# The normalisation before the nearest-match convolution, one half of the images at a time

## The edit

For this one normalisation (number 2, in `APART`) VectorE and ScalarE take the first half through all steps, from its sum to its last multiply, and then the second half. ScalarE's copy of a half from PSUM to XT (for the residual) comes between its square and its root instead of after both roots. TensorE's 12 filling products ahead of both spreads become 1 ahead of the first and 3 ahead of the second, the latter in bank 5. The arguments `between` and `meanwhile` are not used in this call.

```diff
@@ -43,6 +43,7 @@
 TURNED_BY_ACT = 2
 NORM_BANKS = ((0, 7), (0, 3), (0, 1), (0, 5), (5, 3), (0, 5), (0, 1), (0, 5))
 FAR = 2.0 ** 100
+APART = (2,)
 FILL_BN = (6, 6)
 FILL_LAST = 1
 FILL_TAIL, FILL_HATS = 12, 2
@@ -60,7 +61,7 @@
 ON_ACT1 = (4, 4, 4, 4, 4, 4, 3, 3)
 IN_PAIRS = (2, 1, 1, 1, 1, 1, 1, 1)
 ONE, TWO, ABS, SQUARE_TIME, D2_TIME = 12, 37, 20, 23, 11
-FILL_SPREAD = 6
+FILL_SPREAD, FILL_APART = 6, (1, 3)
 LINEAR_AT, SQUARE_AT, NORM_AT, D2_AT = 8, 11, 36, 27
 
 
@@ -420,6 +421,23 @@
                 act.activation(spare[:, tables[0]:tables[0] + 1], cv("one", 1), func)
                 tables[0] += 1
 
+            def deviations_apart(n, eps, between=None):
+
+                table(ACT.Sqrt)
+                for bh in range(NBH):
+                    act.wait_ge(centred, NBH * n + bh + 1)
+                    act.activation(SQ[:, bh * NPIX:(bh + 1) * NPIX], XN[:, bh * NPIX:(bh + 1) * NPIX],
+                                   ACT.Square).then_inc(sq_made, 1)
+                    bk, at = NORM_SRC[n][bh]
+                    kept = act.activation(XT[:, bh * NPIX:(bh + 1) * NPIX], bk[:, at:at + NPIX], ACT.Copy)
+                    if bh:
+                        kept.then_inc(xt_kept, 1)
+                    act.wait_ge(var_ready, NBH * n + bh + 1)
+                    act.activation(sd[:, 8 * bh:8 * bh + 8], var[:, 8 * bh:8 * bh + 8], ACT.Sqrt, scale=1.0 / C,
+                                   bias=cv(eps, 1)).then_inc(sd_ready, 1)
+                    if bh == 0 and between is not None:
+                        between()
+
             def deviations(n, eps):
                 table(ACT.Sqrt)
                 for bh in range(NBH):
@@ -520,7 +538,7 @@
             top2(0)
 
 
-            deviations(2, "eps6")
+            deviations_apart(2, "eps6")
             act.wait_ge(wb_s, 16)
             act.wait_ge(pool_set, 1)
 
@@ -709,13 +727,27 @@
             def per_tile(t):
                 return view(t, 0, [[1, NT], [0, C]])
 
-            def norm(n, sums=None, first=0, step=1):
+            def norm(n, sums=None, first=0, step=1, meanwhile=None):
 
                 half = NT // 2
                 of = lambda t, bh: view(t, bh * NPIX, [[C, half], [1, C]])
                 x = lambda bh: of(XT, bh) if sums is None else view(*NORM_SRC[n][bh], [[C, half], [1, C]])
                 per_tile = lambda t, bh: view(t, bh * half, [[1, half], [0, C]])
                 one = lambda t, bh: t[:, bh * half:(bh + 1) * half]
+                if n in APART:
+                    for bh in range(NBH):
+                        dve.wait_ge(sums, first + step * bh)
+                        link(dve.tensor_reduce(one(s16, bh), x(bh), AX.X, ALU.add))
+                        dve.scalar_tensor_tensor(of(XN, bh), per_tile(s16, bh), -1.0 / C, x(bh), ALU.mult, ALU.add).then_inc(centred, 1)
+                        dve.wait_ge(sq_made, NBH * n + bh + 1)
+                        dve.tensor_reduce(one(var, bh), of(SQ, bh), AX.X, ALU.add).then_inc(var_ready, 1)
+                        if bh and meanwhile is not None:
+                            meanwhile()
+                        dve.wait_ge(sd_ready, NBH * n + bh + 1)
+                        link(dve.reciprocal(one(rstd, bh), one(sd, bh)))
+                        dve.tensor_tensor(of(XN, bh), of(XN, bh), per_tile(rstd, bh), ALU.mult).then_inc(xn_ready, 1)
+                    dve.wait_ge(xn_ready, NBH * (n + 1))
+                    return
                 for bh in range(NBH):
                     if sums is not None:
                         dve.wait_ge(sums, first + step * bh)
@@ -1353,8 +1385,8 @@
             top2(0, wb, {"r": WB["r0"], "rb": WB["rb0"], "eb": WB["eb0"], "ew": WB["ew0"]}, 2)
 
 
-            keep_warm(bank[NORM_BANKS[2][1]], FILL[2])
             for bh in range(NBH):
+                keep_warm(bank[NORM_BANKS[2][1]] if bh == 0 else bank[5], FILL_APART[bh])
                 pe.wait_ge(xn_ready, NBH * 2 + bh + 1)
                 for pair in range(2):
                     for j in range(2):
```

## What the kernel has to compute

```python
def _ln_c(v, eps=1e-06):                       # over the 32 channels of each pixel
    m = jnp.mean(v, axis=1, keepdims=True)
    s = jnp.var(v, axis=1, keepdims=True)
    return (v - m) / jnp.sqrt(s + eps)

def _L1_conv_ref(x, W):
    ...
        return jnp.sum(jnp.abs(wc[None, :, :, None] - P[:, None, :, :]), axis=2)
    neg_l1 = -jax.lax.map(chunk_fn, Wch)
    ...
    d2 = jnp.sum(Wc * Wc, axis=1)[None, :, None] + jnp.sum(P * P, axis=1)[:, None, :] - 2.0 * jnp.einsum('fk,bkl->bfl', Wc, P)
    neg_l2 = -jnp.sqrt(jnp.maximum(d2, EPS))
    out = neg_l2 + jax.lax.stop_gradient(neg_l1 - neg_l2)

t = t + _L0_ffn_ref(_ln_t(t), ...)             # the first experts
x = _from_tokens(t, x)
x = x + _L1_conv_ref(_ln_c(x), L1_conv_W)      # normalise, then the nearest-match stage
```

## The kernel as it stood

| what | value |
|---|---|
| time, median of 3 runs | 421.05 us (420.99 to 421.25) |
| profiled execution: its own time, its span | 421.98 us, 420.2 us |
| busy share of the span: TensorE, VectorE, ScalarE, GpSimd | 91%, 79%, 69%, 40% |
| mean granted TensorE clock of the span | 0.983 |
| granted TensorE clock from 44 to 80 us | 1.00 |

### Its profile

How to read it: one execution, slowest core, us unless ns; L and a number is a source line. 1 busy time by engine, 2 the same in 40 slices (tenths; PEclk the granted TensorE clock), 3 DMA queues, 4 the chain that set the end, 5 groups by cost and what they waited for, 6 DMA issues and landing times.

```text
span 420.2 us, 9885 instructions
## 1 busy us (share of the span) xinstructions
PE 382.7 (91%) x4014; PEld 262.8 (63%) x4014; DVE 332.3 (79%) x660; ACT 289.1 (69%) x514; POOL 166.0 (40%) x138
## 2 busy tenths in 40 slices
PE   6789999989899898989999989899999999999897
PEld 5576942223237756666777657577678687666575
DVE  3869698899974486999999577999996676999551
ACT  4845286998946469898760588997822617999471
POOL 5001400000000059799998277999994050000000
PEclk9988999999999999999999999999999799999999
DMA  7300040000006000000000000000000000000000
GB/s 305 130 2 0 2 96 2 2 0 2 2 15 260 2 2 2 2 2 2 2 0 2 2 2 2 2 2 2 2 2 1 2 2 0 3 2 2 2 2 27
DMA packets 1630, 9.29 MB, mean 22 GB/s; under 512 B 209, under 2 KB 977, under 8 KB 1105
## 3 DMA queue, kind: packets, MB, share of 16 engines
q1 hardware_dynamic: 1440, 8.59, 5.7%
q10 hardware_dynamic: 144, 0.07, 0.1%
HBM read 7.40 MB, written 0.26 MB: 18 GB/s over the span
## 4 chain that ended last, share of the span: by engine, by line
PE 32%; DVE 28%; ACT 22%; POOL 10%; issue 7%; DMA 1%; DVEq 0%; SPq 0%; ACTq 0%; POOLq 0%
ACT RINGS L662 7%; PE bank L1385 6%; DVE wb L968 4%; PE bank L1116 4%; POOL wb L371 4%; ACT RINGS L590 3%; PE bank L1463 3%; DVE RINGS L874 2%; ACT RINGS L593 2%; DVE PRD L968 2%; DVE RINGS L865 2%; POOL PRD L371 2%; PE bank L1374 2%; PE bank L1446 2%; DVE SMT L995 2%
## 5 line engine op out<-in xcount | busy, mean ns | idle before, releaser
L1463 PE MATMUL bank<-VB,RINGS 64*128 64x144 f32 x1152 | 93.3, 298 | 5.7 <-DVE VB L959 1.8
L1463 PEld LDWEIGHTS bank<-VB,RINGS 64*128 64x128 f32 x1152 | 75.6, 186 | 27.7 <-issue 10.7
L1116 PE MATMUL bank<-cst 128*128 128x128 f32 x442 | 62.5, 284 | 0.0
L1116 PEld LDWEIGHTS bank<-cst 128*128 128x128 f32 x442 | 55.7, 195 | 6.1 <-issue 3.7
L354 POOL TENSOR_TENSOR HY<-OM,cst 128x324 f32<-128x324 f32 x16 | 11.5, 747 | 116.4 <-DVE LXA L921 112.5
L968 DVE TENSOR_TENSOR PRD<-bank,HY 128x864 f32<-128x864 f32 x48 | 50.0, 1050 | 6.4 <-PE bank L1463 6.4
L590 ACT ACTIVATE RINGS<-bank,cst 128x768 f32<-128x768 f32 x48 | 42.5, 886 | 17.0 <-PE bank L1446 16.9
L968 DVE TENSOR_TENSOR wb<-bank,HY 128x864 f32<-128x864 f32 x48 | 50.3, 1049 | 4.3 <-PE bank L1463 4.3
L593 ACT ACTIVATE RINGS<-RINGS,cst 128x768 f32<-128x768 f32 x48 | 44.9, 936 | 1.6
L531 ACT ACTIVATE RINGS<-PRD,wb 128x2048 f32<-128x2048 f32 (+1 forms) x21 | 39.5, 1920 | 4.5 <-PE bank L1385 3.4
L1385 PE MATMUL bank<-RINGS,cst 128*32 128x512 f32 x336 | 39.7, 594 | 2.4 <-DVE RINGS L874 2.0
(11 more groups left out here) (277 smaller groups left out, 714.9 us busy)
## 6 DMA issues: line engine op xcount, KB each, us to landing
wd<-in_wd SPq DMA_DIRECT2D x1, 2793.0 KB, 10.8
wb<-in_wb SPq DMA_DIRECT2D x1, 2112.0 KB, 10.2
wc<-in_wc SPq DMA_DIRECT2D x1, 1027.0 KB, 12.2
cst<-in_cst SPq DMA_DIRECT2D x1, 766.0 KB, 5.6
PRD<-PRD SPq DMA_DIRECT2D x1, 324.0 KB, 3.4
PRD<-PRD SPq DMA_DIRECT2D x1, 323.9 KB, 4.7
PRD<-PRD SPq DMA_DIRECT2D x1, 323.8 KB, 5.5
XC<-in_x SPq DMA_DIRECT2D x2, 128.0 KB, 2.4
```

Of the source, the lines that this page charges most:

```text
L1116: pe.matmul(bk[:, 0:P], ident, ident, start=True, stop=True)
L1463: ins = pe.matmul(view(bank[q % 2 * 2 + gp], k3 * NR, [[3 * NR, 2 * CG], [1, NR]]), view(HX, b % 2 * HXN + (3 * t + k3) * NPIX + half * P, ...
```

## On the chip

About level: a run takes 0.35% less time than it did.

| what | before | after |
|---|---|---|
| time, median of 12 runs each | 421.26 us | 419.93 us (419.74 to 420.26) |
| ratio to before, 95% interval | | 0.9965 (0.9956 to 0.9973) |
| profiled execution: time, span | 421.98 us, 420.2 us | 419.93 us, 418.1 us |
| first half's sum to first distance sum on TensorE | 56.21 - 45.59 = 10.62 us | 54.16 - 44.99 = 9.17 us |
| first distance sum on TensorE to the end of the span | 363.99 us | 363.94 us |

What follows compares the result with a forecast made beforehand. The prediction took a dependent chain, not an engine at its peak, to set the end where the change acts. Taking 1.5 us off the path gave 421.05 - 1.5 = 419.5 us, with a range of 418.7 to 420.7.

Steps and rivals of the forecast that it cites:

- The first half alone: Normalisation on VectorE and ScalarE: first half goes alone, taking 2.7 to 2.8 us from 45.59, ready about 48.35 instead of 50.67.
- The second half was to be ready no earlier than before: VectorE normalises the second half from 48.35 to about 51.1 us; its spread then starts at once.
- VectorE's first copy out of PSUM: VectorE's copy of the first half, at 52.83 us before, waits for VectorE itself to about 51.15: 1.7 us saved.
- The second spread: TensorE's spread of the second half ends at about 53.0 us instead of 54.41, 1.4 us earlier.
- VectorE's first maximum over the second half: Moves from 55.41 us to about 53.85, and with it TensorE's first distance sums; 1.5 us off the path.
- ScalarE's copy of a half for the residual: ScalarE's copy to XT, moved ahead of the root, fits into VectorE's variance sum.
- All of the gain was to reach the end: Everything after the following TensorE, VectorE and ScalarE chain depends on its end, so all 1.5 us arrive at the end.
- The way to slower: Filler cut from 12 to 4 halves the clock: spreads, first distance sums doubled, about 423 us; slower by over 0.2%: 0.05.

## Looking back

### Why the prediction was right

It forecast faster by 1.5 us, to 419.5 us; measured were 419.93 us against 421.26 us in the same series, a ratio of 0.9965 (0.9956 to 0.9973).

The main cause: TensorE now spreads the first half (writes it, channels first, into PSUM) while VectorE and ScalarE normalise the second half. So the second spread starts as soon as its half is ready instead of behind the first, and the copies and distances of the first half are out of the way sooner too. From VectorE's sum over the first half to TensorE's first distance sum (here: the stretch) the kernel took 10.62 us before and 9.17 us after. About 1.2 of these 1.45 us are the earlier end of the second spread; about 0.2 are a copy of the second half on ScalarE that stood behind its distances of the first half and came last before, and does not now. It takes both parts of the change. With the new order on VectorE and ScalarE alone, and the 12 filling products left in their place, the stretch was 10.45 us and the kernel 421.19 us against 421.33 us, no measurable gain (ratio 0.9983 to 1.0006): the first half was ready 2.2 us before the filler was through. With the new filler alone the first spread started no earlier (50.69 us against 50.71 us) and the kernel took 423.73 us, 2.4 us more.

The steps of the forecast follow one by one. The profile of the changed kernel reached the first half's sum at 44.99 us, 0.60 us earlier than the 45.59 us of the kernel before, for reasons ahead of the change; so 0.60 us is added where its times are set against forecast ones.

- The first half alone was to be normalised in 2.7 to 2.8 us: measured 44.99 to 47.79, 2.80 us. Right.
- The second half was to be ready no earlier than before, at 51.1 us: 50.52 + 0.60 = 51.12 us, against 51.24 us before. Right; the second half gains only that its spread starts at once.
- VectorE's first copy out of PSUM was to wait for VectorE itself and come at 51.15 us: 50.55 + 0.60 = 51.15 us. Right.
- The second spread was to end at 53.0 us, 1.4 us earlier than before, and VectorE's first maximum over the second half to start at 53.85 us, 1.56 us earlier: 53.19 and 53.94 us, 1.2 and 1.47 us earlier. Small misses: the 3 filling products ended 0.15 us behind the second half's last multiply, and the second spread took 1.93 us on the path. Without any filler at this place the stretch was 9.13 us, 0.04 us less, and the kernel took 419.76 us. From the end of the second spread to the maximum there were 0.75 us, less than the 0.85 us of the forecast and the 1.00 us before.
- ScalarE's copy of a half for the residual, moved ahead of the root, was to fit beside VectorE's sum of squares. It ran from 46.22 to 46.59 us, that sum from 46.34 to 46.76 us. Right; with the copy moved back behind the roots the stretch stayed at 9.17 us and the kernel at 419.89 us.
- All of the gain was to reach the end: the first distance sum moved by 2.05 us between the two profiles and the last output copy by 2.06 us (0.60 us of both lies ahead of the change).
- The way to slower, a clock that falls for want of filler, did not come: the granted clock was 1.00 from 44 to 80 us, and even without any filler here, with TensorE idle for 0.51 and 0.77 us, the spreads took 1.96 and 1.95 us. It is a real danger at this place, though. With the new filler and the old order TensorE was idle for 2.55 us, and the clock then stood at 0.50 from 52 to 55 us. The forecast priced this case with spreads twice as long; there they took 2.67 and 2.08 us, as the clock fell a microsecond into the first and was back soon after the second had begun.
- The median of 419.93 us lies 0.4 us above the point forecast. Half of that is the kernel before, 421.26 us in the longer series instead of the 421.05 us from which the sum started; the rest is 1.33 us instead of 1.5 us, within the interval.

The Trainium skill, page "Perfetto Trace Analysis", section "Optimizing Scalar/DVE Operations", says that where these engines are not saturated but leave bubbles on others, breaking up instructions may let work finish sooner. This case agrees in part: the instructions were already cut in halves before, and it was their order, with the filler out of the way, that gave the 1.45 us.

Not tried is the smaller filler under the old order with the clock held up, so the split of its 2.4 us into filler on the path (0.9 us) and half clock (1.5 us) is worked out and not shown.

### What to carry to other kernels

Where several engines hand two halves to each other step by step, look for the engine that waits for the whole round: taking one half through first lets the consumer work beside the other half. If the second half is ready no earlier than before, the consumer's own end moves by at most its time for one half (1.95 us here; the second spread ended 1.2 us earlier). What follows the first half may leave the path as well (0.2 us here). Products that fill a wait are work in the queue: when an input comes earlier, count what stands ahead of its consumer, or the head start is lost in filler (2.2 us here). And when a wait was shortened the filler could shrink with it here, but not without it: with 2.55 us idle the clock fell, with 0.77 us it did not. Where between the two it begins to fall was not measured.

### What the runs showed of the hardware

With the new filler and the old order TensorE was idle from 48.15 to 50.69 us, and the granted clock did not fall during that time but behind it: it was 1.00 from 48 to 51 us, 0.88 in the next microsecond, when TensorE was spreading again, and 0.50 from 52 to 55 us, though TensorE was busy all that time. So the price fell on the work behind the gap: 1.65 us instead of 0.94 us for the same 3 filling products. This is one profile; all five runs of that kernel took 423.68 us or more.
